# A computed order of steps replaced by a written table, with some waits called in another order

**Profiler page.** How to read it: one execution, slowest core, us unless ns; L and a number is a source line. 1 busy time by engine, 2 the same in 40 slices (tenths; PEclk the granted TensorE clock), 3 DMA queues, 4 the chain that set the end, 5 groups by cost and what they waited for, 6 DMA issues and landing times. The chain is left out here.

```text
span 299.5 us, 6322 instructions; the slowest of 8 cores (289.4 to 299.5 us)
## 1 busy us (share of the span) xinstructions
PE 262.7 (88%) x2318; PEld 181.6 (61%) x2318; DVE 222.6 (74%) x655; ACT 194.6 (65%) x330; POOL 64.2 (21%) x129
## 2 busy tenths in 40 slices
PE   8778999899999999999957999399896999999942
...
PEclk9999999979999999999999999869999899999995
...
GB/s 143 65 0 44 160 212 167 283 181 1 2 2 0 2 1 2 1 2 0 2 0 1 0 74 109 129 0 2 100 74 139 2 0 2 3 2 34 1 33 38
DMA packets 10627, 15.10 MB, mean 50 GB/s; under 512 B 1270, under 2 KB 8420, under 8 KB 10596
## 3 DMA queue, kind: packets, MB, share of 16 engines
...
## 5 line engine op out<-in xcount | busy, mean ns | idle before, releaser
L1230 ACT ACTIVATE probs<-st 125x500 f32<-125x500 f32 x168 | 91.3, 586 | 36.5 <-PE st L955 34.4
L1541 DVE CUSTOM_DVE_ANT_0 bank<-bank,causal 125x500 f32<-125x500 f32 (+1 forms) x128 | 77.0, 626 | 15.4 <-PE bank L935 14.6
L935 PE MATMUL bank<-kp,qp 96*125 96x250 bf16 (+1 forms) x384 | 70.0, 276 | 7.8 <-DMA kp<-spread 5.4
L955 PE MATMUL st<-qp,kp 108*125 108x250 bf16 (+1 forms) x384 | 61.4, 268 | 4.0 <-ACT probs L1230 2.3
L935 PEld LDWEIGHTS bank<-kp,qp 96*125 96x125 bf16 x384 | 45.0, 143 | 30.1 <-issue 11.8
L1399 POOL TENSOR_SCALAR_AFFINE_SELECT probs<-probs 125x500 f32<-125x500 f32 x48 | 30.8, 644 | 137.1 <-ACT probs L1230 137.0
L973 PE MATMUL acc<-probs,va 125*17 125x250 f32 (+1 forms) x768 | 53.1, 357 | 0.1
L955 PEld LDWEIGHTS st<-qp,kp 108*125 108x125 bf16 x384 | 40.1, 141 | 15.5 <-ACT probs L1230 11.7
L1186 ACT ACTIVATE qp<-bank 12x1000 bf16<-12x1000 bf16 (+1 forms) x32 | 31.4, 994 | 7.4 <-PE bank L1160 5.1
L1544 DVE TENSOR_REDUCE mx<-bank 125x1 f32<-125x250 f32 x64 | 26.5, 414 | 5.0 <-PE bank L935 4.9
L1186 ACT ACTIVATE xt<-bank 128x500 f32<-128x500 f32 (+4 forms) x24 | 12.8, 533 | 21.3 <-PE bank L853 11.4
...
## 6 DMA issues: line engine op xcount, KB each, us to landing
...
```

Source lines behind the costliest of these rows:

```text
L935: last = mm(o[0:TB, j * n + k:j * n + k + w], qp[0:KROWS, p, h0 + j, i % BP * TB:(i % BP + 1) * TB], kp[layer][0:KROWS, (k0 + k) // TP, h0 ...
L955: last = mm(st[n % SBANKS][0:TB, j * nq:(j + 1) * nq], kp[layer][:, kb // BP, h, kb % BP * TB:(kb % BP + 1) * TB], qp[:, p, h, TP - nq:TP] ...
L1230: nc.scalar.activation(probs[:, chunk % RING, half * 500:(half + 1) * 500], st[n % SBANKS][0:TB, 0:500], ACT.Exp, scale=scale).then_inc(s_ ...
L1541: ins = v.tensor_tensor_reduce(o[0:TB, 0:n], o[0:TB, 0:n], causal[:, SPLIT * TB - n:SPLIT * TB], 1.0, NEG, ALU.add, ALU.max, to)
```

**Timings so far.**

| what | value |
|---|---|
| median of 3 runs | 299.07 us (296.61 to 313.21) |
| profiled execution, its own time | 301.24 us |
| its span, slowest core (core 2) | 299.5 us; the 8 cores 289.4 to 299.5 us |
| granted TensorE clock, by core | 0.963 to 0.982 |
| TensorE (PE) busy | 262.7 us, 88% |
| VectorE (DVE) busy | 222.6 us, 74% |
| ScalarE (ACT) busy | 194.6 us, 65% |
| GpSimd (POOL) busy | 64.2 us, 21% |

**Computes.**

```python
h = tok(x, W, b)                     # EWMA forwards and backwards over time, then 128 -> 256, plus bias
h = h + attn0(layernorm(h))          # 16 heads of 16, causal, softmax(q k / 16), v; then 256 -> 256
h = h + moe(layernorm(h))            # top-1 of 8 experts: layernorm, 256 -> 64, gelu, 64 -> 256
h = h + attn1(layernorm(h))          # rotary positions on q and k, causal, softmax(q k / 4), v; 256 -> 256
h = h + quantised(layernorm(h))      # per-row int8 rounding of both operands, 256 -> 256, rescaled
```

**Change tried.**

`program()` and its duration and priority tables go. Each engine's list is now written in the kernel as text, and the written lists are not those that `program()` gave. The waits of several steps are called in another order, one wait is added in `values` (on the copied value rows, where the table may let them come late), and two waits before masked `max` units are called once in all, not for every unit of layer 0. All arithmetic, instructions with operands, shapes and dependencies between steps are as before. Below, the core of the diff; the table is shown for the passage between the layers and the end on TensorE, and for the passage on VectorE. Further steps get the same swap of a wait and `take` as `turn` does: `mask`, `rhsturn`, `rhsscale`, `qt`, `turnlast`, `qtlast`, `shift`, and `qk0` on VectorE; `logit` gets the opposite swap.

```diff
@@ -78,6 +78,8 @@
 FIRST_UNIT = [sum(len(u) for u in UNITS[:r]) for r in range(NR)]
 NUNITS = sum(len(u) for u in UNITS)
 SPLIT = 512 // TB
+FIRST_MASKED = next((0, r, u) for r in range(NR) for u, (i, _, together, k0, n) in enumerate(UNITS[r])
+                    if together == 1 and k0 + n == (i + 1) * TB)
 
 
 KEYS = [[BP * p] + list(range(1)) * (p > 0) + [BP * p + 1] + list(range(1, BP * p)) for p in range(NP)]
...
-def program():
...
-    def way_of(s):
-        if s not in way:
-            behind = [way_of(u) for u in users[s]]
-            way[s] = sum(d + HOP for _, d in work[s]) + moved(s) + max(behind + [0])
-            if s in after:
-                way[s] = max(way[s], LINE * max(d for _, d in work[s]) + way_of(after[s]))
-        return way[s]
-
-    for s in reversed(needs):
...
-    while waiting:
-        best = None
-        could = []
-        for s, i in waiting.items():
-            at = ready(s, i)
-            if at is not None:
-                e = work[s][i][0]
-                could.append((max(at, free[e]), -way[s], s, i, e))
-        t0 = min(could)[0]
-        at, _, s, i, e = min((c for c in could if c[0] <= t0), key=lambda c: c[1])
-        d = work[s][i][1]
-        if e == "ACT" and s[0] in ("scores", "w1"):
-            d += TABLE * (s[0] != table)
...
+def step_named(text):
+
+    name, *numbers = text.split(":")
+    return (name, *map(int, numbers))
...
+ORDER_TEXT = {
+    "PE": """
+tok:0 tok:1 tok:2 xt:0:0 qk0:0 qk0:1 xt:0:1 v:0:0 qk:0:0:1 qk:0:1:1 pack:0:0 pack:1:0 pack:0:1 v:0:1 pack:1:1
...
+max:0:7:15 mask:0 scores:0:2:2:5:0 xt:2:0 scores:0:2:2:5:1 values:0:2:2:1 values:0:2:2:2 values:0:2:2:3
+values:0:2:2:4 shift:0:7 logit:1 turn:0:2:0 scores:0:2:3:0:0 scores:0:2:3:0:1 w1:0:0 w1:0:1 scores:0:2:3:1:0
+values:0:2:2:5 xt:2:1 w2:0 scores:0:2:3:1:1 scores:0:2:3:2:0 mask:1 w2:1 w1:1:0 w1:1:1 scores:0:2:3:3:0 xt:3:0
+values:0:2:3:0 scores:0:2:3:3:1 qktok:0 qktok:1 scores:0:2:3:4:0 scores:0:2:3:4:1 w2:2 scores:0:2:3:5:0 w2:3
+scores:0:2:3:5:1 v:1:0 values:0:2:3:1 values:0:2:3:2 values:0:2:3:3 values:0:2:3:4 values:0:2:3:5 turn:0:2:1
+ao:0:2 pack1:0:0:0 pack1:1:0:0 wo:0:4 xt:3:1 wo:0:5 qktok:2 pack1:0:0:1 v:1:1 pack1:1:0:1 pack1:0:1:0 qktok:3
+xt:1:2 pack1:1:1:0 pack1:0:1:1 logit:2 v:1:2 qk:1:0:1 max:1:0:0 xt:2:2 max:1:0:1 mask:2 qk:1:1:1 max:1:0:2
+w1:2:0 max:1:0:3 w1:2:1 max:1:0:4 max:1:0:5 max:1:1:0 w2:4 max:1:1:1 rhsturn pack1:1:1:1 shiftpe:1:0:0 w2:5
+scores:1:0:0:0:0 max:1:1:2 shiftpe:1:0:1 scores:1:0:0:0:1 max:1:1:3 scores:1:0:0:1:0 max:1:1:4 max:1:1:5 v:1:3
+max:1:2:0 scores:1:0:1:0:0 max:1:2:1 scores:1:0:1:0:1 max:1:2:2 xt:3:2 max:1:2:3 scores:1:0:1:1:0 max:1:2:4
+max:1:2:5 max:1:2:6 qktok:4 shiftpe:1:1:0 max:1:2:7 qktok:5 shiftpe:1:1:1 scores:1:0:2:0:0 values:1:0:0:0
+max:1:2:8 scores:1:0:2:0:1 scores:1:0:2:1:0 values:1:0:0:1 max:1:2:9 scores:1:0:3:0:0 max:1:2:10 max:1:2:11
+qk:1:0:2 scores:1:0:3:0:1 qk:1:1:2 scores:1:0:3:1:0 max:1:2:12 max:1:2:13 values:1:0:1:0 values:1:0:1:1
+max:1:2:14 max:1:2:15 rhsscale values:1:0:2:0 max:1:3:0 values:1:0:2:1 max:1:3:1 values:1:0:3:0 values:1:0:3:1
+shiftpe:1:2:0 v:1:4 max:1:3:2 max:1:3:3 scores:1:1:0:0:0 max:1:3:4 max:1:3:5 scores:1:1:0:0:1 turn:1:0:0
+scores:1:1:0:1:0 max:1:3:6 scores:1:1:0:1:1 max:1:3:7 turn:1:0:1 scores:1:1:0:2:0 max:1:3:8 max:1:3:9
...
+qk:1:0:2 scores:1:0:3:0:1 qk:1:1:2 scores:1:0:3:1:0 max:1:2:12 max:1:2:13 values:1:0:1:0 values:1:0:1:1
+max:1:2:14 max:1:2:15 rhsscale values:1:0:2:0 max:1:3:0 values:1:0:2:1 max:1:3:1 values:1:0:3:0 values:1:0:3:1
...
+values:1:2:3:5 wofirst:5 turnlast:4 turnlast:5 aolast:4 aolast:5 wolast:4 wolast:5 qtlast:4 ffnlast:4 qtlast:5
+ffnlast:5
...
+max:0:7:10 apply:1:1 logit:0 max:0:7:11 max:0:7:12 apply:2:0 max:0:7:13 max:0:7:14 max:0:7:15 stats:2:1 logit:1
+turn:0:2:0 rhs w2:0 w2:1 stats:3:0 apply:3:0 qktok:0 qktok:1 w2:2 rest1:0 w2:3 stats:3:1 low1:0 turn:0:2:1
+rest1:1 pack1:1:0:0 wo:0:4 low1:1 wo:0:5 stats:1:2 qktok:2 pack1:1:0:1 stats:2:2 qktok:3 pack1:1:1:0 logit:2
+qk:1:0:1 max:1:0:0 low:1:0:1 qk:1:1:1 low:1:1:1 max:1:0:1 max:1:0:2 max:1:0:3 max:1:0:4 max:1:0:5 max:1:1:0 w2:4
+max:1:1:1 pack1:1:1:1 w2:5 max:1:1:2 stats:3:2 max:1:1:3 max:1:1:4 max:1:1:5 max:1:2:0 max:1:2:1 max:1:2:2
+max:1:2:3 max:1:2:4 max:1:2:5 max:1:2:6 qktok:4 max:1:2:7 qktok:5 max:1:2:8 max:1:2:9 max:1:2:10 max:1:2:11
+qk:1:0:2 max:1:2:12 max:1:2:13 low:1:0:2 qk:1:1:2 max:1:2:14 max:1:2:15 low:1:1:2 max:1:3:0 max:1:3:1 max:1:3:2
...
 STEPS = all_steps()
-ORDER = program()
+ORDER = {engine: [step_named(s) for s in text.split()] for engine, text in ORDER_TEXT.items()}
...
-            def by_rows(s, result, t, weights):
+            def by_rows(s, result, t, weights, *loaded):
 
                 o = take(pe, s, result)
+                for landed in loaded:
+                    pe.wait_ge(landed, 16)
                 for c in range(KC):
...
@@ -890,8 +829,8 @@
                             last = mm(o[:, c * TP:(c + 1) * TP], w_qvk[:, k, col:col + 128], xt[:, k, tokens(p)],
                                       start=(k == 0), stop=(k == KC - 1))
                 else:
+                    pe.wait_ge(s_qr, BP * (p + 1))
                     o = take(pe, s)
-                    pe.wait_ge(s_qr, BP * (p + 1))
                     for c in range(KC):
                         col = w * D + c * 128
                         for j in range(BP):
@@ -960,15 +899,17 @@
                 a = (layer * NP + p) * NG + g
                 n = CHUNKS[s[1:]]
                 nq, kb = queries_of(p, k), KEYS[p][k]
+                if k == 0:
+                    if a == 0:
+                        pe.wait_ge(s_zeroed, 1)
+
+                    need(pe, s_osb, a - ABANKS + 1)
                 if diagonal(p, k):
                     pe.wait_ge(s_masked, 2 * a + (kb - BP * p) + 1)
                 else:
                     pe.wait_ge(s_exp, SCORES[score_steps(layer, p, g, k)[-1]] + 1)
-                if k == 0:
-                    if a == 0:
-                        pe.wait_ge(s_zeroed, 1)
-
-                    need(pe, s_osb, a - ABANKS + 1)
+                if g == 0 and diagonal(p, k):
+                    await_done(pe, ("v", layer, kb))
                 for j in range(GH):
                     last = mm(acc[32 * j:32 * j + DH + 1, a % ABANKS, TP - nq:TP], va[layer][:, kb, g * GH + j, :],
                               probs[:, n % RING, j * nq:(j + 1) * nq], start=(k == 0), stop=False,
@@ -977,8 +918,8 @@
 
             def turn(s, layer, p, pair):
                 a = (layer * NP + p) * NG + 2 * pair
+                pe.wait_ge(s_osb, a + 2)
                 o = take(pe, s)
-                pe.wait_ge(s_osb, a + 2)
                 for t in range(BP):
                     for i in range(2):
                         last = nc.tensor.transpose(o[0:TB, (t * 2 + i) * 128:(t * 2 + i + 1) * 128],
...
@@ -1223,10 +1162,10 @@
             def scores(s, layer, p, g, k, half):
                 scale = (1.0 / 16.0, 0.25)[layer]
                 n, chunk = SCORES[s], CHUNKS[layer, p, g, k]
+                act.wait_ge(s_scores, n + 1)
                 if half == 0:
 
                     need(act, s_pv, chunk - RING + 1)
-                act.wait_ge(s_scores, n + 1)
                 nc.scalar.activation(probs[:, chunk % RING, half * 500:(half + 1) * 500], st[n % SBANKS][0:TB, 0:500],
                                      ACT.Exp, scale=scale).then_inc(s_exp, 1)
 
@@ -1499,8 +1438,8 @@
                 consumed(v.tensor_tensor(res[:, t, :], o[0:TB, 0:D], res[:, t, :], ALU.add), s)
 
             def qk(s, layer, w, p):
+                dve.wait_ge(s_high[layer], made(layer, w, p))
                 o = await_full(dve, s)
-                dve.wait_ge(s_high[layer], made(layer, w, p))
 
                 if (layer, p) != (0, 1):
                     before = (layer, p - 1) if p > 1 else (0, NP - 1)
@@ -1535,7 +1474,7 @@
                     mx2[:, i % BP, h - h0, min(k0, 1):min(k0, 1) + 1]
                 if nh == 1 and k0 + n == (i + 1) * TB:
 
-                    if layer == 0:
+                    if (layer, r, u) == FIRST_MASKED:
                         dve.wait_ge(s_load["causal"], 16)
                         dve.wait_ge(s_zeros, 1)
                     ins = v.tensor_tensor_reduce(o[0:TB, 0:n], o[0:TB, 0:n], causal[:, SPLIT * TB - n:SPLIT * TB], 1.0,
...
```

More of the change, by code:

```diff
@@ L143, in max_work @@
[L143 to L177, removed]
@@ new lines @@
+qk:0:0:2 max:0:1:0 shiftpe:0:0:0 max:0:1:1 qk:0:1:2 max:0:1:2 max:0:1:3 scores:0:0:0:0:0 max:0:1:4 max:0:1:5
+scores:0:0:0:0:1 shiftpe:0:0:1 v:0:3 scores:0:0:0:1:0 max:0:2:0 max:0:2:1 values:0:0:0:0 max:0:2:2
+scores:0:0:1:0:0 shiftpe:0:1:0 max:0:2:3 scores:0:0:1:0:1 max:0:2:4 v:0:4 max:0:2:5 max:0:2:6 scores:0:0:1:1:0
+max:0:2:7 values:0:0:0:1 scores:0:0:2:0:0 max:0:2:8 shiftpe:0:1:1 max:0:2:9 scores:0:0:2:0:1 max:0:2:10
+max:0:2:11 max:0:2:12 values:0:0:1:0 values:0:0:1:1 max:0:2:13 scores:0:0:2:1:0 max:0:2:14 max:0:2:15
@@ new lines @@
```

(112 more changed lines are left out.)

201 lines of the change are left out of this document (35 added, 166 removed), and 5 rows, old and new, of the table FIRST.

**Forecast.** The prediction took TensorE to bound the kernel, with only a few holes left: 2.5 us back in the first, 1.5 in the second, nothing in the third, so minus 4 us from 299.07, to 295.0 us, range 289.5 to 300.5.

**Outcome.** Faster: a run takes 8.1% less time than it did.

The changed kernel takes 274.61 us (median of 4 runs) against 297.84 us of the kernel before (median of 4 runs); the ratio is 0.919 with a 95% interval from 0.914 to 0.924. That is about 24 us less, six times the 4 us that were forecast, and outside the range. (The two medians are 23.2 us apart; each holds one slow run, and the ratio is of the fast ones.)

A forecast was written before the change was run, and what follows sets the result against it.

The forecast's parts named there:

- the first one of the prediction: Whole kernel: TensorE bounds it, busy nearly all the time, and only a few holes are left to gain; minus 4 us.
- the first hole: Passage between the layers, 150 to 164 us: TensorE idles 5.0 of 14.0 us; 2.5 us expected back.
- the second hole: 187 to 200 us, TensorE idle 5.1 us at clock 0.74; 1.5 us expected back from strips issued earlier.
- the third hole: 224 to 234 us, TensorE idle 2.6 us, with waits for head strips brought by DMA; nothing expected back.
- The tail: Last 14.5 us, where TensorE works 4.8 us behind VectorE; forecast to keep its chain.
- The waits' order: Reordered waits across the kernel: said to remove no dependency and counted as zero.
- The danger named as the strongest: Late engines hold up ready steps; doubled DMA waits and no gain give about 304.5 us; slower by over 2%: 0.08.
- two separate gains: Follow-up theory: experts' passage and layer 1 gain separately; old lists up to layer 1, then new: 284 to 288 us.

**Why the prediction was wrong.**

**The main cause of the measured outcome** is the written lists, not the order of the waits: with the lists alone the kernel took 0.927 of the time before, with the waits alone 0.9955, with both 0.919. The lists gain mainly by keeping TensorE's matmuls close together in the two attention stretches. The middle and end of layer 0's attention took 53.2 us in place of 60.7 and the attention of layer 1 took 78.1 in place of 86.1, 15.5 of 23.9 us, as means of the 8 cores. In layer 0 this is the order alone, as TensorE had its full clock on every core. In layer 1 part of it is clock: on the three cores that kept the full clock there before, the stretch took 84.3 to 84.5 us, against a mean of 78.1 after, so some 6 of the 8.0 us are the order's. Whether TensorE's list or those of the other engines carry more of it was not tried. With the new lists in use only through layer 0's attention the kernel already took 288.45 us, against 297.24 with the old lists and the same waits.

**The step that failed** is the first one of the prediction: that TensorE is busy nearly all the time, so that the few holes with idle time, worth 4 us, are all there is to gain. The busy share was read as work. TensorE's drawn matmuls overlap; a matmul of 250 columns is drawn 0.27 us long and the next may start after about 0.11 us, so a stall below some 0.16 us between two of them is never idle time. Put every step of TensorE's list at the lower fifth of the times that it took in the eight kernels of this study, from its first matmul to the next step's. Then all of its work is about 225 us, an estimate. Of the 299.5 us before, 75 were over it, and only 37 of them were printed as idle; the new lists took back 27 of the 75. Those who ask whether TensorE is full have a better line, the weight loads. In the windows view from 60 to 90 and 90 to 120 us (the second pair of figures is that of the weight loads), first of the kernel with the old lists and the new waits:

```profile
60.00:90.00 30.00, 28.52 (x325) 18.75 (x324) 24.56 (x83) 23.10 (x41) 7.59 (x10) 1.00 0.26 92
90.00:120.00 30.00, 29.39 (x298) 18.95 (x297) 27.85 (x102) 21.23 (x40) 5.74 (x11) 1.00 0.01 1
```

and then of the changed kernel:

```profile
60.00:90.00 30.00, 28.22 (x316) 21.28 (x315) 24.54 (x84) 20.12 (x38) 6.99 (x10) 0.94 0.37 109
90.00:120.00 30.00, 29.65 (x308) 21.60 (x307) 28.13 (x106) 24.22 (x43) 7.54 (x16) 1.00 0.01 2
```

TensorE's busy time (the first figure after the length) is the same in both to 0.3 us. The weight loads beside it went from 37.7 to 42.9 us in the same 60 us (as means of the 8 cores, from 38.1 to 43.5 us). The Trainium skill says this in "Perfetto Trace Analysis", section "Identifying the Most-Contended Engine": matmul busy time is not a good measure of the room that is left, and the share of the weight loads is to be taken in its place, beside the arithmetic done against the peak. The trace agrees: over the span the loads' share is 61% before and 67% after, with the same 181 us of loads.

Where the waits went shows at the loads of the shifted scores (idle time before them, and what ended it), before and after:

```profile
L955 PEld LDWEIGHTS st<-qp,kp 108*125 108x125 bf16 x384 | 40.1, 141 | 15.5 <-ACT probs L1230 11.7
L894 PEld LDWEIGHTS st<-qp,kp 108*125 108x125 bf16 x384 | 40.0, 138 | 10.8 <-ACT probs L1169 6.1
```

The exponentials leave the two score banks at ScalarE's pace. The new list puts more other products between two scores, so the bank is more often free when the next scores come up: scores straight behind scores occur 23 times and not 44. As means of the 8 cores the idle time before these loads was 15.8 us before, 15.0 with the new waits alone, 12.2 with the new lists alone and 10.7 with both.

A second share is in the products with the values. Going over to a values step from another kind of step costs 0.19 us more than going from one values step to the next: the step ahead then takes 0.09 us more than the lower fifth of its kind, and in a row of values steps 0.10 us less (medians over all cores). The old list goes over 87 times, the new one 64 times, so 23 x 0.19 = 4.4 us go, an estimate. No run of its own shows this share, and why the change of kind costs time isn't shown either. The two shares make some 9 of the 24 us; what is left of the two attention stretches' gain is not split up.

**Point by point.** In the first hole, at the passage, I had 2.5 us back. TensorE's idle time there fell by 3.7 us, and the whole stretch from the experts to layer 1 is 2.8 us shorter, so this was about right.

In the second hole, ahead of layer 1's second part, 1.5 us were forecast and 3.2 us came. On the three cores that kept the full clock there before, the stretch went from 13.8 us to 12.4 to 12.7 us, about as forecast; the rest came on the five cores where the clock had fallen. The prediction had quoted the low clock and put nothing for it. The 6.8 us at half clock that stood there on the core shown are gone. Over the 8 cores, TensorE stood at half clock for 8.5 us on average ahead of the last stretch before, and for 0.9 us after. Each fall came behind idle time of TensorE, 1.4 to 3.1 us of it in the 5 us ahead, so filling holes paid twice; if TensorE bound the whole of these 7.6 us, that is at most 3.8 us of the 24.

In the third hole, ahead of layer 1's third part, I had nothing, and its 2.6 us of idle time went. Sending the third part's strips earlier does not do it by itself: with the steps ahead of them moved forward in the old lists, under the new waits, the time was 0.9985 of before, and 0.9955 without that move.

The tail kept its length, 14.5 us with 4.9 us of products, as forecast. The waits' order was counted as zero and measured 0.9955 (0.991 to 1.000), nearly zero. The danger named as the strongest, a table that is exact for one set of durations and so fragile, did not show: the spans of the 8 cores lie between 268.6 and 272.3 us, closer together than the 289.4 to 299.5 us before. What is true in it showed at the seam where old lists were followed by new ones in layer 1, with 4 us lost, up to 2 of them to the clock and the rest probably to steps that were less far along than the list took them to be; that kernel took 292.96 us and not the 284 to 288 that two separate gains had promised.
